# Loading the first tile's B, C and x during the preparation, and moving a small subtraction from GpSimd to VectorE

### Which function is being tuned?

```python
def _L0_attn_ref(u, ...):                     # u: 4 x 1024 x 128, layer-normed; H, P, N = 32, 64, 64
    proj = u @ in_proj_w.T                    # z, x, B, C, dt, theta, lambda
    dt = softplus(dt_raw + dt_bias); A = -exp(A_log)
    Bm = _rms(Braw, B_norm_w)[:, :, None, :] + B_bias
    Cm = _rms(Craw, C_norm_w)[:, :, None, :] + C_bias
    tc = cumsum(theta, axis=1)
    Bm, Cm = rope(Bm), rope(Cm)               # by cos(tc), sin(tc), per head
    alpha = exp(dt * A); gamma = lam * dt; beta = (1 - lam) * dt * alpha
    # per head and token: Bx = x B^T; h = alpha h + gamma Bx + beta Bx_before; y = h C
    y = (y + xh * D) * silu(z)
    return _rms(y, norm_w) @ out_proj_w.T

xn = _layernorm(x)
g = silu(fake_quant_fp8(xn) @ fake_quant_fp8(weight).T + bias)   # e4m3, one scale per tensor
x = x + _L0_attn_ref(xn, ...) * g
```

### What was edited?

Two buffers of the loop, `bcs` (16 KB in a partition) and `xns` (4 KB), now live through both blocks. In `prepare` the buffer `bcs` serves as `big` until B and C are transposed; what used `big` in the gate passes now lies in `tmp`, which B and C leave when they are stored. After the first tables of sines are spread, SyncE loads x and then B and C of super-tile 0 into `xns` and `bcs`; the loads at the head of `units` are gone, except for `tcs`. `kk` shares memory with `stage2`. The two subtractions of the logarithm's parts, by POOL before, are done by DVE, after its gate passes 1 and 3. POOL is left with the multiplication of `dec` by `kk`, which no longer waits for the logarithm's second part. The cutting and transposing of the logarithm's parts, and the store of them, stand one gate pass later.

```diff
+def load_bc(sp, K, bc_d, t, landed):
+
+    src = bc_d[t].rearrange("(i n) t -> n i t", i=2)
+    bcs = K["bcs"]
+    for j in range(2):
+        sp.dma_start(bcs[64 * j:64 * j + 64, t % 2, 0:4:2, :], src).then_inc(landed, 16)
+        for f in range(2):
+            r = 64 * j + 32 * f
+            sp.dma_start(bcs[r:r + 32, t % 2, 1:4:2, :], src[32 * (1 - f):32 * (2 - f)]).then_inc(landed, 16)
...
-        big = sb("a_big", [P, NC * P])
+        big = K["bcs"][:].rearrange("p i a t -> p (i a t)")
...
-        kk = sb("a_kk", [P, NC * H])
+        kk = stage2[:, 0:NC * H]
...
-        by_two = lambda a: big[:, a * ST:(a + 2) * ST].rearrange("p (i t) -> p i t", i=2)
-        fv, fmag, fgate, small = by_two(0), by_two(2), by_two(4), big[:, 6 * ST:7 * ST]
+        by_two = lambda a: tmp[:, a * ST:(a + 2) * ST].rearrange("p (i t) -> p i t", i=2)
+        fv, fmag, fgate, small = by_two(0), by_two(2), by_two(4), tmp[:, 6 * ST:7 * ST]
...
                 spread(sp, K, p, dup_stored)
+            sp.wait_ge(stored[0], 16)
+            sp.dma_start(K["xns"][:, 0, :], xn_d[0]).then_inc(xn_loaded, 16)
+            sp.wait_ge(stored[2], 16)
+            sp.wait_ge(pr_done, 1)
+            sp.wait_ge(bcT_t, 8)
+            load_bc(sp, K, bc_d, 0, bc_loaded)
             sp.wait_ge(cumT_a, 2)
...
-                if t == 5:
+                if t == 6:
                     sp.wait_ge(logT_out, 4)
...
-            for i in range(2):
-                pool.wait_ge(log_cut, i + 1)
-                nc.gpsimd.tensor_tensor(s[2].rearrange("p (c h) -> p c h", h=H), s[2].rearrange("p (c h) -> p c h", h=H), cum3[:, :, H * i:H * i + H], ALU.subtract).then_inc(log_left, 1)
+            pool.wait_ge(kk_done, 2)
             pool.wait_ge(dec_done, 1)
-            nc.gpsimd.tensor_tensor(K["dec"][:], K["dec"][:], kk[:], ALU.mult).then_inc(log_left, 1)
+            nc.gpsimd.tensor_tensor(K["dec"][:], K["dec"][:], kk, ALU.mult).then_inc(dec_scaled, 1)
...
-                if t in (3, 4):
+                if t in (4, 5):
                     pe.wait_ge(log_cut, 3)
-                    for g in (2 * t - 6, 2 * t - 5):
-                        if t == 3:
+                    for g in (2 * t - 8, 2 * t - 7):
+                        if t == 4:
...
             dve.wait_ge(w_scaled, 2)
+            dve.wait_ge(stored[2], 16)
+            dve.wait_ge(lin_t, 8)
             quantise(wq[:], wv[:, 0, :], wv[:, 1, :], P)
...
                 quantise(xq[:, t % 2, :], fv[:, t % 2, :], fmag[:, t % 2, :], ST)
+                if t in (1, 3):
+                    i = t // 2
+                    dve.wait_ge(log_cut, i + 1)
+                    lg = s[2].rearrange("p (c h) -> p c h", h=H)
+                    nc.vector.tensor_tensor(lg, lg, cum3[:, :, H * i:H * i + H], ALU.subtract).then_inc(log_left, 1)
...
-            act.wait_ge(pr_done, 1)
-            act.wait_ge(bcT_t, 8)
+            act.wait_ge(stored[2], 16)
+            act.wait_ge(lin_t, 8)
             gate_input(0)
...
-                if t in (1, 3):
-                    log_part((t + 1) // 2)
+                if t in (2, 4):
+                    log_part(t // 2)
...
-            load_bc(0)
-            sp.dma_start(xns[:, 0, :], xn_d[0]).then_inc(xn_loaded, 16)
             sp.dma_start(tcs[:, 0, :], tc_d[0]).then_inc(tc_loaded, 16)
```

More of the change, by code:

```diff
@@ L74, in spread, with prepare @@
             sp.dma_start(K["trig"][r:r + 32, p, :, :], K["tri"][32 * h:32 * h + 32, d:3:2 - d, :]).then_inc(landed, 16)
-def prepare(nc, K, dram, scratch, cum_stored, logs_stored):
+BC_LOADS = 16 * 6
+def load_bc(sp, K, bc_d, t, landed):
[6 more added lines that the diff above has]
+            sp.dma_start(bcs[r:r + 32, t % 2, 1:4:2, :], src[32 * (1 - f):32 * (2 - f)]).then_inc(landed, 16)
+def prepare(nc, K, dram, scratch, cum_stored, logs_stored, bc_loaded, xn_loaded):
     u, w_in, dt_bias, a_log, d_skip, b_norm, c_norm, b_bias, c_bias, norm_w, w_out, ffn_w, ffn_b = dram
@@ L166, in prepare @@
         kk_done, log_left, log_cut = sem("a_kk_done"), sem("a_log_left"), sem("a_log_cut")
+        dec_scaled = sem("a_dec_scaled")
         logT_t, logT_out = sem("a_logT_t"), sem("a_logT_out")
@@ L518, in rsqrt_refined @@
                 link(nc.vector.tensor_tensor(r, r, t, ALU.mult))
-            big3 = big[:].rearrange("p (c m) -> p c m", c=NC)
+            big3 = big.rearrange("p (c m) -> p c m", c=NC)
             mean, xv, xroot, xr, xt = [st32[:, i, 0:NC] for i in range(5)]
@@ L568, in _ @@
             one_h = lambda a: bcast(rowb[:, a * H:(a + 1) * H].unsqueeze(1), [P, NC, H])
-            big64 = big[:].rearrange("p (g n) -> p g n", n=N)
+            big64 = big.rearrange("p (g n) -> p g n", n=N)
             tmp64 = tmp[:].rearrange("p (g n) -> p g n", n=N)
@@ L619, in _ @@
             link(nc.vector.scalar_tensor_tensor(out=s[1], in0=s[2], scalar=-1.0, in1=s[1], op0=ALU.add, op1=ALU.subtract))
-            link(nc.vector.scalar_tensor_tensor(out=s[0], in0=s[0], scalar=0.0, in1=kk[:], op0=ALU.max, op1=ALU.add))
+            link(nc.vector.scalar_tensor_tensor(out=s[0], in0=s[0], scalar=0.0, in1=kk, op0=ALU.max, op1=ALU.add))
             dve.wait_ge(inv_done, 2)
@@ L783, in _ @@
             act.wait_ge(one_more, 1)
-            nc.scalar.activation(kk[:], s[2], ACT.Ln).then_inc(log_done, 1)
+            nc.scalar.activation(kk, s[2], ACT.Ln).then_inc(log_done, 1)
             bc_transposed(4)
             act.wait_ge(log_done, 2)
-            nc.scalar.activation(K["dec"][:], kk[:], ACT.Exp, scale=-1.0).then_inc(inv_done, 1)
+            nc.scalar.activation(K["dec"][:], kk, ACT.Exp, scale=-1.0).then_inc(inv_done, 1)
             nc.scalar.activation(s[3], s[3], ACT.Exp, scale=-1.0).then_inc(inv_done, 1)
@@ L838, in _ @@
                     act.wait_ge(kk_done, 2)
-                    nc.scalar.activation(s[2], kk[:], ACT.Ln).then_inc(log_left, 1)
+                    nc.scalar.activation(s[2], kk, ACT.Ln).then_inc(log_left, 1)
                 act.wait_ge(cumT_t, g + 1)
@@ L868, in _, with units @@
                                        ps_bf[g % 2][0:3 * H].rearrange("p c t -> p (c t)")).then_inc(logT_out, 1)
-def units(nc, K, u, scratch, cum_stored, logs_stored, out):
+def units(nc, K, u, scratch, cum_stored, logs_stored, bc_loaded, xn_loaded, out):
     xn_d, tc_d, bc_d, cum_d, cumt_d, gate_d, logs_d, ecum_d = scratch
@@ L888, in units @@
         Yp = [bank("y0"), bank("y1")]
-        BC_LOADS = 16 * 6
         trig, tri = K["trig"], K["tri"]
-        xns = sb("xns", [P, 2, ST])
+        xns, bcs = K["xns"], K["bcs"]
         tcs = sb("tcs", [P, 2, ST])
-        bcs = sb("bcs", [P, 2, 4, ST])
         rnd = sb("rnd", [P, ST])
@@ L915, in units @@
         tch = sb("tch", [P, CS])
-        tc_loaded, xn_loaded, bc_loaded = sem("tc_loaded"), sem("xn_loaded"), sem("bc_loaded")
+        tc_loaded = sem("tc_loaded")
         cum_loaded = sem("cum_loaded")
@@ L992, in load_eb @@
                     sp.dma_start(eb[64 * j:64 * j + 64], bcast(src.unsqueeze(0), [64, 2, ST])).then_inc(eb_loaded, 16)
[L994 to L1000, removed]
             def spread_next(t, q):
@@ L1036, in _ @@
                         sp.wait_ge(part_ready, at(T8, t, 0))
-                        load_bc(t + 1)
+                        load_bc(sp, K, bc_d, t + 1, bc_loaded)
                     if q == 2 and more:
@@ L1545, in program @@
         shapes = dict(ident=[P, P], ones=[P, P], w_zx=[P, 2 * DI], w_th=[P, H * 32], w_o=[P, DI], prmT=[P, 80],
-                      cols=[P, 2], carry=[P, 2, NP, HD], trig=[P, 2, 2, ST], tri=[P, 3, ST], cc=[P, NC * H],
+                      cols=[P, 2], carry=[P, 2, NP, HD], trig=[P, 2, 2, ST], tri=[P, 3, ST], bcs=[P, 2, 4, ST], xns=[P, 2, ST], cc=[P, NC * H],
                       dec=[P, NC * H], dtot=[P, NC * NP])
@@ L1552, in program @@
         logs_stored = ctx.enter_context(nc.semaphore("logs_stored"))
-        prepare(nc, K, dram, scratch, cum_stored, logs_stored)
-        units(nc, K, dram[0], scratch, cum_stored, logs_stored, out)
+        bc_loaded = ctx.enter_context(nc.semaphore("bc_loaded"))
+        xn_loaded = ctx.enter_context(nc.semaphore("xn_loaded"))
+        prepare(nc, K, dram, scratch, cum_stored, logs_stored, bc_loaded, xn_loaded)
+        units(nc, K, dram[0], scratch, cum_stored, logs_stored, bc_loaded, xn_loaded, out)
 NAMES = ["u", "in_proj_w", "dt_bias", "A_log", "D", "B_norm_w", "C_norm_w", "B_bias", "C_bias", "norm_w", "out_proj_w"]
```

### Where does the old version spend its time?

The page is one execution under the profiler, slowest core; times in us unless marked ns, Lnnn a source line. Parts: engine busy times, 40 slices in busy tenths (PEclk is TensorE's granted clock), DMA queues, the critical chain, the costliest instruction groups (busy, mean ns, idle before and its releaser), DMA issues. The chain is left out here.

```text
span 1259.3 us, 30431 instructions
## 1 busy us (share of the span) xinstructions
PE 1121.2 (89%) x11442; PEld 819.0 (65%) x11442; DVE 1185.8 (94%) x1795; ACT 820.9 (65%) x1270; POOL 766.8 (61%) x594
## 2 busy tenths in 40 slices
PE   3876489999999999999999999999999999999996
PEld 3753266667667667667666766666776676676665
DVE  7899489999999999999999999999999999999994
ACT  4677256666766676667666666667666666667663
POOL 4002146766766667666776676666766676767664
PEclk9875589999999999999999999999999999999999
DMA  8534554433544454445544364446443554433440
GB/s 188 194 100 100 133 118 120 116 88 92 145 119 102 109 128 113 101 99 135 128 119 95 86 146 113 102 109 135 111 104 96 131 127 120 97 86 94 113 102 26
DMA packets 91888, 142.94 MB, mean 114 GB/s; under 512 B 19326, under 2 KB 38591, under 8 KB 91327
## 3 DMA queue, kind: packets, MB, share of 16 engines
q1 hardware_dynamic: 91743, 141.00, 45.9%
HBM read 58.68 MB, written 13.37 MB: 57 GB/s over the span
## 5 line engine op out<-in xcount | busy, mean ns | idle before, releaser
L1477 POOL TENSOR_TENSOR rot<-part 128x512 f32<-128x512 f32 x256 | 383.2, 1497 | 362.0 <-DVE part L1274 362.0
L1274 DVE SCALAR_TENSOR_TENSOR part<-bcs,k_prmT,k_trig 128x512 f32<-128x512 f32 x512 | 565.1, 1151 | 18.4 <-DMA bcs<-bc_t 15.5
L1408 ACT ACTIVATE E<-d 128x512 f32<-128x512 f32 x256 | 151.9, 594 | 170.5 <-PE d L1102 170.2
L1486 POOL TENSOR_TENSOR ce<-rot,eb 128x512 f32<-128x512 f32 x128 | 182.2, 1444 | 0.0
L1292 DVE TENSOR_TENSOR M<-s,E 128x512 f32<-128x512 f32 x256 | 163.5, 678 | 2.4 <-PE s L1113 1.8
L1113 PE MATMUL s<-rot 64*128 64x128 f32 x2048 | 149.7, 285 | 14.0 <-POOL rot L1477 13.9
L1113 PEld LDWEIGHTS s<-rot 64*128 64x128 f32 x2048 | 126.5, 188 | 51.2 <-issue 50.7
L1530 POOL TENSOR_TENSOR sqa<-sqa,sq 128x512 f32<-128x512 f32 x112 | 142.6, 1273 | 16.2 <-ACT sq L1418 7.8
L1087 PE MATMUL r<-k_w_zx,xns 128*128 128x256 f32 x512 | 134.7, 387 | 15.0 <-DMA xns<-xn_t 13.8
L1413 ACT COPY xk<-r 128x512 f32<-128x512 f32 x128 | 74.9, 588 | 103.0 <-PE r L1087 102.9
L1210 PE MATMUL y<-M,xk 128*64 128x128 f32 x2048 | 140.1, 279 | 0.0
(11 more groups left out here) (254 smaller groups left out, 1686.4 us busy)
## 6 DMA issues: line engine op xcount, KB each, us to landing
k_trig<-k_tri SPq DMA_DIRECT2D x512, 128.0 KB, 2.9
eb<-ecum_rows SPq DMA_DIRECT2D x128, 256.0 KB, 4.7
bcs<-bc_t SPq DMA_DIRECT2D x16, 256.0 KB, 3.9
bcs<-bc_t SPq DMA_DIRECT2D x32, 128.0 KB, 3.8
a_big<-in_L_attn_u SPq DMA_DIRECT2D x4, 512.0 KB, 6.1
xn_t<-a_xnT SPq DMA_DIRECT2D x1, 2048.0 KB, 11.4
tc_t<-a_tcT SPq DMA_DIRECT2D x1, 2048.0 KB, 15.9
bc_t<-a_tmp SPq DMA_DIRECT2D x1, 2048.0 KB, 8.0
```

The lines of the kernel that those rows point to most:

```text
L1274: nc.vector.scalar_tensor_tensor(out=part[:, 2 * p + f, :], in0=bcs[:, (t + q // NQ) % 2, 2 * w + f, :], scalar=col, in1=trig[:, p, 1 - f, ...
L1408: nc.scalar.activation(E[:, h % 2, :], Dp[:], ACT.Exp).then_inc(e_ready, 1)
L1477: nc.gpsimd.tensor_tensor(rot[:, q % 2, p, w, :], part[:, 2 * p, :], part[:, 2 * p + 1, :], ALU.add).then_inc(rot_ready, 1)
L1486: nc.gpsimd.tensor_tensor(ce[:, p, :], rot[:, q % 2, p, 1, :], eb[:, p, :], ALU.mult).then_inc(ce_ready, 1)
```

### How long did it take before?

| | before |
|---|---|
| median of 3 runs | 1266.17 us (1259.84 to 1267.21) |
| profiled execution | 1261.08 us, span 1259.3 us |
| busy, share of the span | PE 89%, DVE 94%, ACT 65%, POOL 61% |
| DVE busy from 80 to 100 us, 100 to 120, 120 to 140, 140 to 160 | 17.40, 19.21, 11.58, 8.69 us |
| PE busy in the same stretches | 14.47, 11.81, 14.31, 3.79 us |
| PE's granted clock in them (share of full speed) | 0.84, 0.50, 0.50, 0.50 |

### What happened to the run time?

About level: a run takes 0.46% less time than it did.

The changed kernel takes 1255.01 us (median of 22 runs, 1253.04 to 1261.3); the kernel before, run beside it, 1260.96 us (median of 22 runs, 1258.47 to 1267.37). The ratio is 0.9954, 95% interval 0.9937 to 0.9971, so the change saves about 0.5%, some 6 us. The runs of both kernels lie at two levels about 6.5 us apart, whatever the kernel; two of the three runs in the table of before were at the upper one, which is why its median reads 1266.17 us there. The profiled execution after took 1254.11 us, with a span of 1252.2 us against 1259.3 us.

The account below looks back on a forecast made before the run. The prediction took the border between the two blocks, not busy engines, as the bound where the change acts. It summed 7.95 us there and 1.5 us from the gate passes to about 9.5 us, from 1266.17 to 1256.7 us, range 1250.5 to 1261.5.

Parts of the forecast that it names:

- Removes 7.95 us from the path: Border between the blocks: with both buffers filled during the preparation, DVE and PE start at the block change, saving 7.95 us.
- DVE freed of POOL: Gate passes: three stretched DVE operations cost about 5.5 us, two subtractions add 2.4 us; DVE gets ahead by 2 to 3 us.
- 1.5 us of it reach the end: Last gate passes: later transposes and PE at half clock leave 1.5 us of DVE's 2 to 3 us lead.
- its case for the other side: Preparation: the log's store between the last two gate stores and later transposes add about 10 us, giving 1267 us.
- The forecast of a change within 1%: Whole kernel: chance 0.76 that the time changes by no more than 1%; faster 0.21, slower 0.03.

### Why was the prediction partly right?

**The main cause.** The gain comes from the loads of B, C and x issued during the preparation: with them put back alone the kernel took 1259.71 us, ratio 0.9992 (0.9973 to 1.0011) to the kernel before, and with them (and the two shared buffers) as the only change 1255.83 us, ratio 0.9968 (0.9949 to 0.9987); the whole change has 0.9954 (0.9937 to 0.9971). From SyncE's first DMA issue in the main loop to DVE's first rotation of B and C it was 7.95 us, and is 3.42 us. These 4.5 us, and 1.5 us by which the preparation became shorter (3.2 us less in the gate passes, 1.7 us more behind them), make 6.0 us; the times differ by 5.95 us.

**"Removes 7.95 us from the path": the step that failed.** The prediction said that DVE and PE would start as soon as the blocks change, that no new wait would follow, and counted the whole 7.95 us. The place of the gain was right, and PE does start 1.5 us after the first issue, but for DVE only 4.5 us came. A second wait lay hidden under the first and ended 0.7 us ahead of it: two flags for the sines, which SyncE raises itself, in the order of its program, after the issues of `tcs`, the decay's rows and `eb`. No transfer was waited for; those issues alone take SyncE from 139.22 to 142.56 us. That DVE won 4.5 us and not 0.7 is because the issues of the loads, 4.0 us of SyncE's time, had stood ahead of the flags as well. With the flags raised ahead of all issues, DVE's first rotation came 1.13 us after the first issue, and 1.9 of the 2.3 us were still won where PE transposes the first rotated B; the kernel took 1253.11 us. So even then 6.8 of the 7.95 us came, for DVE did not start at the moment of the first issue. The Trainium skill (DMA: Bandwidth & Descriptors, "Issuing engines are not separate DMA queues") calls the sequencer's time to initiate a DMA "usually small relative to the DMA itself". Each issue here is short too (0.33 us for `tcs`, which took 3.3 us from issue to landing), but the 3.3 us of all of them in a row were the wait.

**DVE freed of POOL: right, and a little undersized.** The prediction put three operations of DVE that POOL stretches at 5.5 us, two subtractions on DVE at 2.4 us, and expected DVE to be ahead by 2 to 3 us, as POOL's multiplication of the decay, now earlier, might still hold DVE once. It held it nowhere: the two DVE operations that start beside it take 0.69 and 0.68 us, as they did before. Two of the three stretched operations ran beside POOL's subtractions and the third beside this multiplication. They took 2.50, 2.66 and 2.45 us instead of 0.69, 0.69 and 0.43, which is 5.8 us too much; the subtractions take 1.22 us each on DVE. The passes became 3.2 us shorter, in the changed kernel and in the one with the loads put back; with the subtractions on POOL again they took 35.05 us as before. The subtractions and the shift by one pass were undone together, so their shares are read from the rows and were not separated by a run. The operations that were held agree with the Trainium skill (GPSIMD Engine Reference, "Specifications"): GpSimd's SBUF interfaces are shared with VectorE, and they contend when a VectorE instruction has two SBUF inputs or runs in a 2-port perf mode. Two of the three have two inputs in SBUF; the third, a scaling with one input, takes 0.43 us where two-input operations of its size take 0.69, which fits such a mode but does not show it.

**"1.5 us of it reach the end": the number was met by luck, for another reason.** The prediction expected the loss in the last gate passes, from the later transposes and from PE at half clock. There almost nothing was lost: the rows above give 5.8 - 2.4 = 3.4 us, and the passes are 3.2 us shorter. The loss came behind the passes, by what the prediction had named only as its case for the other side: the three stores of the logarithm's parts now stand between the last two gate stores. The last silu ends 3.2 us sooner once the different starts are taken out, but from there to the main loop's first issue it takes 6.63 to 6.94 us and not 4.92. With the loads put back, what is left is 1.1 us at the first issue; this is read from the trace, for the time (1259.71 against 1260.70 us) is within its interval. With the log's store one pass sooner the distance was 4.56 us and the kernel took 1252.92 us. The prediction had put this at 10 us, enough to eat the gain whole; it cost about 2 us (6.63 - 4.56).

**The profiled pair flatters the change.** It shows 7.1 us of span (1259.3 less 1252.2). About 0.9 us of that was there before the gate passes began (100.75 us against 101.66). There PE's granted clock stayed at full speed in the changed kernel's profile and not in that of before, and two pairs of matmuls ahead of the sines took 1.02 us each instead of 1.76 and 1.91. The profiles of the kernels with the flags first, with the loads alone and with the loads put back have the clock's fall as before (0.71 to 0.75 from 88 to 92 us) and start the passes at 101.53 to 101.72 us; the one with the log's store sooner has 1.00 there and starts at 101.03 us. The kernel with the flags first runs the very program of the changed kernel up to the main loop, and starts its passes 0.8 us later. So most of this share belongs to the execution, not to the change.

**The time was right by two errors that cancel.** 1256.7 us was 1266.17 less 9.5. The start was 5.2 us too high, for the median of the kernel before is 1260.96 us in 22 runs, and the saving 3.5 us too large, for it is about 6 us (1260.96 - 1255.01). As a ratio the prediction was 0.9925, outside the measured 0.9937 to 0.9971. The forecast of a change within 1% held.

### What carries over to other kernels?

Before a wait is counted as won in full, look for what else the same instruction waits for, and when that will come once the change is made: here two flags had come only 0.7 us ahead of the data, and with the loads gone they were the wait. A flag that an issuing engine raises itself comes only after every issue ahead of it, so raise it first, as soon as what it tells is true. And when small work is moved later, see what it now stands in front of: three stores ahead of the last one cost some 2 us of the 3.2 us that a faster VectorE had won.

### What did the runs show of the hardware?

POOL's multiplication of `dec`, now earlier, ran beside DVE without holding it. The changed kernel's timeline:

```profile
95.50 2.36 POOL L353 TENSOR_TENSOR k_dec<-k_dec,a_stage 128x1024 f32<-128x1024 f32 x1 [75.85 <-DVE a_stage L699]
96.05 0.69 DVE L706 SCALAR_TENSOR_TENSOR a_dl<-a_tcT,a_ps 128x512 f32<-128x512 f32 x1
96.65 0.68 DVE L710 COPY a_cumT<-a_psx 96x1024 bf16<-96x1024 bf16 x1
```

Both DVE operations start while POOL is busy and take what they took in the kernel before with POOL idle (0.69 and 0.68 us). One reads a tile in SBUF and one in PSUM, the other a tile in PSUM alone. With the subtractions and this multiplication put back to their old places on POOL, it stood beside a scaling on DVE from SBUF to SBUF, and that took 2.46 us instead of 0.43. So in these runs the cost of the same POOL operation depended on what DVE did at that moment.

The granted clock of PE differed between executions where the program is the same. From 88 to 92 us (busy time of each engine with its count, PE's clock, DMA share, GB/s), first the kernel before, then the changed one, then the changed one with the flags raised first, which differs from it only in the main loop:

```profile
88.00:92.00 4.00, 3.33 (x5) 1.34 (x6) 3.86 (x10) 3.31 (x6) 0.00 (x0) 0.72 0.00 0
```

```profile
88.00:92.00 4.00, 3.08 (x7) 1.44 (x8) 3.86 (x10) 3.44 (x6) 0.00 (x0) 1.00 0.23 44
```

```profile
88.00:92.00 4.00, 3.48 (x6) 1.52 (x7) 3.86 (x9) 3.17 (x6) 0.00 (x0) 0.71 0.13 26
```

In all three the clock had been at full speed from 84 to 88 us, with PE idle for 3.68, 3.45 and 3.64 us before its matmuls at 88.67, 88.92 and 88.52 us. In the first and the third it fell to the lower level (1.2 GHz) for part of the stretch, in the second it stayed at 2.4 GHz. What chose between them is not shown by these runs.
